# Another order of VectorE's work in the turn of a two-stage transformer layer: residual, h of block 0 and reciprocal each moved ahead

### Which function is being tuned?

```python
def attn(x, qkv_weight, proj_weight, proj_bias):
    qkv = relu(einsum('bnc,oc->bno', x, qkv_weight)).reshape(B, N, 3, H, D)
    q, k, v = qkv[:, :, 0], qkv[:, :, 1], qkv[:, :, 2]
    v_pad = concatenate([v, ones((B, N, H, 1))], axis=-1)
    vk = einsum('bnhe,bnhd->bhed', v_pad, k)
    vk_q = einsum('bhed,bnhd->bnhe', vk, q)
    att = (vk_q[..., :D] / (vk_q[..., D:] + 1e-15)).reshape(B, N, C)
    return einsum('bnc,oc->bno', att, proj_weight) + proj_bias

def ffn(x, w_gate, w_up, w_down):          # int weights, each times 1/127
    h = silu(einsum('bsd,hd->bsh', x, wg)) * einsum('bsd,hd->bsh', x, wu)
    return einsum('bsh,dh->bsd', h, wd)

x = layernorm(x + attn(x, ...))
x = layernorm(x + ffn(x, ...))
```

### What does the change do?

Nothing is computed differently; four things change their place in VectorE's list. The residual `r2_add` of the turn goes ahead of the transposes of att's blocks. The statistics of `r2` leave the end of the turn and go behind h of block 0 of the next one, and the aggregation behind h of block 1. Denominator and reciprocal (`rden_of`) are split from `att_of` and go ahead of the low part of the turned x1. In the first turn all of att goes ahead of it.

```diff
--- before.py
+++ after.py
@@ -539,7 +539,7 @@
                 nc.vector.tensor_tensor(vk[:], vkv.unsqueeze(2).to_broadcast([P, KC, 2, NW]),
                                         own[:].unsqueeze(1).to_broadcast([P, KC, 2, NW]), ALU.mult).then_inc(vk_ok, 1)
 
-            def att_of(b, turned=False):
+            def rden_of(b):
 
                 dve.wait_ge(num_mm, b + 1)
                 nc.vector.tensor_scalar(
@@ -547,6 +547,9 @@
                     num_ps[:, :, :, :, GC:NW].rearrange("p m t g u -> p m (t g) u"), DEN_EPS, None, ALU.add).then_inc(den_ok, 1)
                 dve.wait_ge(den_ok, b + 1)
                 nc.vector.reciprocal(rden[:], den[:]).then_inc(rden_ok, 1)
+
+            def att_of(b, turned=False):
+
                 dve.wait_ge(rden_ok, b + 1)
                 if turned:
 
@@ -697,6 +700,7 @@
             vk_of(0, A)
             dve.wait_ge(wd_in, 16)
             rounded(wd_hi[:], wd_raw[:], w_hi_ok, 2)
+            rden_of(0)
             att_of(0, turned=True)
             xT_lo_of(2)
             attT_lo_of(0)
@@ -737,11 +741,12 @@
 
             def ffn_half(i):
 
+                h_of(i - 1, 0)
+                stats_2(i - 1)
                 dve.wait_ge(st2_ok, i - 1)
-                h_of(i - 1, 0)
+                h_of(i - 1, 1)
                 aggregated(st2, mv2, mv2_ok)
                 variance(i - 2, mv2, mv2_ok, ve2, ve2_ok)
-                h_of(i - 1, 1)
                 h_lo_of(i - 1, 0)
                 h_of(i - 1, 2)
                 h_lo_of(i - 1, 1)
@@ -751,6 +756,11 @@
                 h_of(i - 1, 4)
                 h_lo_of(i - 1, 3)
                 h_of(i - 1, 5)
+
+            def stats_2(b):
+                dve.wait_ge(r2_ok[1], b)
+                stats(st2, r2, 0)
+                stats(st2, r2, 1, st2_ok)
 
             def variance_1(i):
                 dve.wait_ge(st1_ok, i)
@@ -778,15 +788,13 @@
                 h_lo_of(0, 5)
                 vk_of(2)
                 xT_lo_of(3)
+                rden_of(2)
+                att_of(2)
                 x1T_lo_spread(1)
-                att_of(2)
-                att_blocks(2)
                 dve.wait_ge(x1_first_ok, 1)
                 for n in range(2):
                     r2_add(0, n, x1)
-                dve.wait_ge(r2_ok[1], 1)
-                stats(st2, r2, 0)
-                stats(st2, r2, 1, st2_ok)
+                att_blocks(2)
 
             def attention_half(i):
                 r1_of(i)
@@ -799,15 +807,14 @@
                 vk_of(i + 1)
                 if not isinstance(i, int) or i + 2 < NB:
                     xT_lo_of(i + 2)
+                rden_of(i + 1)
                 x1T_lo_spread(i)
                 att_of(i + 1)
-                att_blocks(i + 1)
                 for n in range(2):
                     r2_add(i - 1, n, x1)
-                dve.wait_ge(r2_ok[1], i)
-                stats(st2, r2, 0)
-                stats(st2, r2, 1, st2_ok)
-
+                att_blocks(i + 1)
+
+            rden_of(1)
             att_of(1, turned=True)
             first_turn()
             ffn_half(2)
```

### Where does the old version spend its time?

The page is one execution under the profiler, slowest core; times in us unless marked ns, Lnnn a source line. Parts: engine busy times, 40 slices in busy tenths (PEclk is TensorE's granted clock), DMA queues, the critical chain, the costliest instruction groups (busy, mean ns, idle before and its releaser), DMA issues.

```text
span 513.8 us, 11656 instructions
## 1 busy us (share of the span) xinstructions
PE 501.5 (98%) x4588; PEld 415.7 (81%) x4588; DVE 424.0 (83%) x986; ACT 227.2 (44%) x384; POOL 82.6 (16%) x69
## 2 busy tenths in 40 slices
PE   8999989999999999999999999999999999999996
PEld 5788868878788887888878788887888878788885
DVE  6778788787898888788887888888788887887996
ACT  3665334254442535425354442535425264442443
POOL 1230021101212110121101212110121101112102
PEclk9999989999999999999999999999999999999999
DMA  8302250443514336251443515335251443415102
GB/s 322 147 26 83 85 196 24 152 163 115 211 41 165 121 122 204 82 193 52 163 163 122 204 41 169 117 122 204 82 206 43 161 162 122 163 44 180 64 1 84
DMA packets 48305, 65.79 MB, mean 128 GB/s; under 512 B 2976, under 2 KB 32416, under 8 KB 48288
## 3 DMA queue, kind: packets, MB, share of 16 engines
q1 hardware_dynamic: 48144, 65.29, 36.2%
q10 hardware_dynamic: 144, 0.26, 0.2%
HBM read 35.14 MB, written 23.07 MB: 113 GB/s over the span
## 4 chain that ended last, share of the span: by engine, by line
DVE 34%; issue 32%; DMA 15%; PE 9%; POOL 6%; ACT 3%; DVEq 0%; POOLq 0%
DMA wd_raw<-x_way 9%; POOL rstd L280 6%; DMA x_way<-wu_raw 6%; DVE att L564 4%; DVE r L649 4%; DVE wg_raw L716 3%; DVE st L588 3%; DVE r L636 3%; DVE h L522 3%; DVE rden L549 3%; PE up_ps L910 3%; PE gate_ps L910 3%; DVE x1T_lo L515 2%; DVE wu_raw L716 2%; PE abcd_ps L910 2%
## 5 line engine op out<-in xcount | busy, mean ns | idle before, releaser
L346 ACT ACTIVATE h_hi<-h 128x512 fp32r<-128x512 f32 (+1 forms) x97 | 60.6, 626 | 91.2 <-DVE h L522 90.6
L522 DVE SCALAR_TENSOR_TENSOR h<-up_ps,silu 128x512 f32<-128x512 f32 x95 | 65.5, 690 | 27.5 <-ACT silu L351 26.7
L351 ACT ACTIVATE silu<-gate_ps 128x512 f32<-128x512 f32 x95 | 54.6, 589 | 71.3 <-PE gate_ps L910 71.3
L280 POOL TENSOR_TENSOR rstd<-ve,minus_half 128x4 f32<-128x4 f32 (+2 forms) x37 | 39.6, 1071 | 270.7 <-DVE ve L600 270.7
L910 PE MATMUL gate_ps<-x1T_hi,wg_hi 128*128 128x512 f32 x192 | 77.8, 405 | 4.7 <-DVE r L636 3.5
L910 PE MATMUL up_ps<-x1T_hi,wu_hi 128*128 128x512 f32 x192 | 77.5, 404 | 0.0
L910 PE MATMUL gate_ps<-x1T_lo,wg_hi 128*128 128x512 f32 x192 | 76.8, 400 | 0.0
L910 PE MATMUL up_ps<-x1T_lo,wu_hi 128*128 128x512 f32 x192 | 75.8, 395 | 0.0
L515 DVE TENSOR_TENSOR h_lo<-h,h_hi 128x512 fp32r<-128x512 f32 (+1 forms) x97 | 65.3, 674 | 0.3 <-ACT h_hi L346 0.2
L296 POOL TENSOR_TENSOR xb<-x_raw,bias_sb 128x1024 f32<-128x1024 f32 x16 | 38.4, 2400 | 147.3 <-DVE den L545 146.3
L343 ACT ACTIVATE kv<-abcd_ps 128x512 f32<-128x512 f32 x55 | 32.9, 601 | 54.8 <-PE abcd_ps L910 54.8
(11 more groups left out here) (169 smaller groups left out, 1023.6 us busy)
## 6 DMA issues: line engine op xcount, KB each, us to landing
x_raw<-x_tok SPq DMA_DIRECT2D x16, 512.0 KB, 5.5
out<-out_sb SPq DMA_DIRECT2D x15, 512.0 KB, 2.6
xT_raw<-x_chan SPq DMA_DIRECT2D x14, 512.0 KB, 5.8
x_way<-wu_raw SPq DMA_DIRECT2D x28, 256.0 KB, 2.1
wd_raw<-x_way SPq DMA_DIRECT2D x28, 256.0 KB, 2.9
att_way<-wg_raw SPq DMA_DIRECT2D x28, 256.0 KB, 2.1
wkv_raw<-att_way SPq DMA_DIRECT2D x28, 256.0 KB, 3.1
x<-r SPq DMA_DIRECT2D x14, 512.0 KB, 4.5
```

Source lines behind the costliest of these rows:

```text
L280: nc.gpsimd.tensor_tensor(rs[:, tiles], ve[:, tiles], minus_half[:, tiles], ALU.pow).then_inc(rs_ok, 1)
L346: nc.scalar.activation(dst, src, ACT.Copy).then_inc(ok, 1)
L351: nc.scalar.activation(silu[:, j % 2, :], gate_ps[bank_of(b, j)][:], ACT.Silu, scale=WSCALE).then_inc(silu_ok[j], 1)
L522: nc.vector.scalar_tensor_tensor(out=h[:, j, :], in0=up_ps[bank_of(b, j)][:], scalar=WSCALE, in1=silu[:, j % 2, :], op0=ALU.mult, op1=ALU. ...
```

### How fast was the old version?

| | |
|---|---|
| time, median of 3 runs | 516.33 us (515.64 to 518.04) |
| profiled execution | 515.8 us, span 513.8 us |
| TensorE matmuls busy | 501.5 us, 98% of the span |
| VectorE busy | 424.0 us, 83% |
| ScalarE busy | 227.2 us, 44% |
| GpSimd busy | 82.6 us, 16% |
| mean granted clock of TensorE | 0.996 of full speed |

### What was predicted before the run?

The prediction took TensorE, 98% busy, as the bound; 6 us of residual stops, 3.3 us for h and 2 us of longer matmuls made about 11 us, so 505.5. It expected 505.6 us, range 502.5 to 510.5.

### What happened to the run time?

Run time went down by 1.6%.

The changed kernel took 508.14 us (median of 4 runs, 507.89 to 508.44) against 516.19 us for the kernel before in the same comparison: a ratio of 0.9838, 95% interval 0.9813 to 0.9863. It is faster by 8.05 us; 505.6 us was forecast, and the range of 502.5 to 510.5 us held it.

What follows compares the result with a forecast made beforehand.

Steps and rivals of the forecast that it cites:

- TensorE as the bound: In the steady turn TensorE, busy for 98% of the span, sets the time and loses only short stops for VectorE.
- The residual first: At gate's block 1, the residual ahead of att's transposes removes TensorE's stops: 9.4 us over 14 turns, some 6 us gained.
- the longer matmuls behind them: After each removed TensorE stop the next matmul is about 0.1 us longer; avoiding this gives another 2 us.
- The size for h: At up's block 2, the first of each turn's stops for h goes, near 0.25 us each, 3.3 us in all.
- The reciprocal: In VectorE's list it slips into the 0.9 us wait for the turned x1, keeping the residual from starting later; little alone.
- Residual and h earlier by 1.3 and 1.4 us: In VectorE's list the residual moves 1.3 us earlier and h of block 0 about 1.4, each more than its stop.
- The blocks of att later: They leave about 1.1 us later; their trip back of some 5.6 us still fits, with a few tenths to spare.
- The first turns: The longest of the residual's stops, 2.9 us, lies in the first turn, counted within the 9.4 us over 14 turns.

### Why the time came out near the forecast, with several steps of it wrong

**The main cause.** VectorE's lateness with h of block 0 held the whole turn, and moving h ahead of the statistics removed it. That move alone took the kernel from 518.15 to 507.2 us and the steady turn from 30.74 to 29.99 us. TensorE's up of blocks 2 to 5 had waited for h in nearly every turn (11.3 us over 51 waits); with the move one wait of 0.6 us is left. The lateness ran on through the turn. Each h releases ScalarE's rounding and next silu, h of block 5 delays the attention's residual, and x1's trip through DRAM returns that delay to the next turn's residual.

**TensorE as the bound (wrong for the kernel before).** The prediction started from TensorE's 98% busy time and took its stops one by one. The chain that ended last in the kernel before is 34% VectorE, 15% DMA and 9% TensorE (32% is put to no releaser): a loop of VectorE's list and x1's trip, 30.74 us long, where TensorE alone needs 29.96. In the changed kernel it is 86% TensorE. So a stop was worth what it took out of that loop and not its own length.

**The residual first (right that its stop goes, wrong that it adds).** The prediction summed the stops for the residual (6 us) and for h (3.3 us) and the longer matmuls behind them (2 us). With the residual's move alone the kernel took 514.11 us against 518.15: the waits for the residual fell by 8.1 us and those for h rose by 2.8, because h of block 0 still stood behind the same operations. With h's move alone nearly all the residual's stops went from the steady turns as well. So in the steady turn the two moves alone gave 0.23 and 0.75 us and together 0.78. With both moves, and the reciprocal in its old place in the steady turns, it took 501.07 us. The size for h was wrong too: only the first stop of each turn was counted, with a gap of 0.25 us, where all four go.

**The reciprocal (the step that failed).** The prediction had it slip into a wait and keep the residual from starting later. Alone it made the kernel slower, 528.47 us against 518.15. The denominator releases GpSimd's addition of the bias (2.40 us), and this now ran at the same time as VectorE's subtraction for the turned x1, whose two halves took 2.88 us together instead of 1.4. In one turn of the changed kernel the first of them took 2.27 us: it began at 244.89 us, GpSimd's addition ended at 244.21 + 2.40 = 246.61, and 0.55 us later the subtraction was over. So its delay is the 1.7 us that GpSimd's addition had still to run. The Trainium skill ("SBUF — State Buffer", section "Who interferes with whom") says that a VectorE instruction with two inputs in SBUF contends with a GpSimd instruction that reads SBUF, and that the port pair they share is an exclusive lock. The trace agrees: GpSimd's addition stayed at 2.40 us, and VectorE's operation took all the delay. The multiplications for att, with one input in PSUM, took 1.42 us beside the same addition in the kernel before. With GpSimd's addition held back behind the subtraction, and VectorE's order as changed, the steady turn fell from 30.31 to 29.96 us, the same as with the reciprocal put back.

**Residual and h earlier by 1.3 and 1.4 us (too much).** The prediction had the residual 1.3 us and h of block 0 1.4 us earlier in the turn. Measured from the turn's first matmul, the residual came at 1.05 us instead of 1.15 to 1.44, and h of block 0 at 3.47 instead of 3.88 to 4.16. The rest went to the blocked subtraction: with GpSimd's addition held back they came at -0.61 and 2.11 us. This left 30.30 us in the steady turn where 29.96 was to be had, and with it 8.2 us of waits for h.

**The blocks of att later (right that the trip fits, undersized).** The prediction had them leave about 1.1 us later and their reads still arrive in time. The transposes of att began 2.24 us behind the turn's first matmul instead of 0.21, so 2.0 us later and not 1.1, since att itself was late. Still no wait for their reads showed in the steady turn: ScalarE took them up 5.5 us behind the transposes, 8.2 before (the prediction has 7.8). In the turn that ends the loop of turns ScalarE waited twice for them, 1.3 us in all. That turn took 23.91 us instead of 23.16. VectorE waited 1.0 us there for GpSimd's rstd of the second layernorm ahead of h of block 2, and TensorE then stopped 1.2 us for that h. The wait is as long with the reciprocal back in its place, where the turn took 22.76 us; the lengthening comes from h of block 0, at 3.31 us with the reciprocal ahead and at 2.11 without.

**The first turns (undersized).** They gave 4.4 and 1.4 us. The first held a 2.45 us stop of TensorE for the residual, and behind it over 3 us at a granted clock of 0.50, some 1.5 us more, which the prediction left out. The Trainium skill ("TensorE: Matmul & The Clock Gate", "Part 1: The HAM clock gate") says that the array's clock is gated by how busy it has been recently. The granted clock in this case agrees: 0.50 after the stop, 1.00 all through the first turn where the stop was gone. Stops of 2.49 to 2.78 us ahead of the first turn, in three other kernels, were followed by 0.50 too. What the first turn's own part of the change gave, all of att ahead of the turned x1, was not timed alone.

**Why the total was still close.** By luck: two errors of opposite sign nearly cancelled. The h chain gave more than forecast (11 us by itself where 3.3 and a share of the longer matmuls were counted) and the reciprocal, counted as worth little, took about 5 us back. By the traces, from the first turn's start to the end, the change gave 9.9 us (449.5 to 439.6), 5.8 of it in the first two turns and 4.8 in the eleven steady ones, less 0.75 in the last of the loop; the first turn's start lay 2.1 us later, a spread that two traces of the changed kernel alone show (66.37 and 64.51 us). The late starts go with a write of x1 to DRAM that took 3.1 to 3.6 us to land instead of 2.0 to 2.2; why it took longer stays open.

### What carries over to other kernels?

When an engine at 83% busy makes a full one wait, look at the chain that ended last and follow the late operation once around the loop before summing stops. They can be in series: here one move cleared nearly all of them and another handed part of its stop on to the next. Before filling a wait with an operation, look at what its semaphore releases: here it was a GpSimd instruction that then ran against a VectorE operation with both inputs in SBUF. An operation that is moved costs nothing where its engine was waiting anyway, as the statistics did. Moves made together should be timed alone as well; here one of three cost 10 us alone and 5 us beside the others, and was hidden by them.

### What did the runs show of the hardware?

A VectorE subtraction with two SBUF inputs took 2.27 us instead of 0.69 while a GpSimd addition of 128x1024 elements ran, which itself stayed at 2.40 us. A VectorE multiplication with one input in PSUM took 1.42 us beside the same addition and 1.40 without. A stop of TensorE of 2.45 us was followed by over 3 us at half the granted clock, though the engine had been busy at 1.00 before; stops of 2.49, 2.73 and 2.78 us in other traces were as well, one of 1.90 us was not. The same write of 256 KB to DRAM at the same place of the program landed after 2.0 us in some traces and after 3.6 in another.
